# GNN layer with a mixture-of-experts feed-forward on one core: the graph's self-loop moved from TensorE and GpSimd to VectorE in three of four quarters

## Chip, cores and metric

One core of a Trainium2 chip runs the whole program. The metric is the device time in microseconds (us) of one launch; the kernel before was timed in three runs, and one further execution was profiled. TensorE is called PE, VectorE DVE, ScalarE ACT, GpSimd POOL and SyncE SP, as in the profile.

## What is computed

`x` is 2048 x 256, `adj` a 2048 x 2048 symmetric 0/1 matrix. The part that the change touches is the first line of the GNN layer; a routed feed-forward with 8 experts (top 1) and a shared expert follow.

```python
deg = maximum((adj != 0).sum(-1), 1.0)
a_norm = rsqrt(deg) * (adj + eye) * rsqrt(deg)
pooled = a_norm @ xn + xn                   # xn = layernorm(x)
x = x + relu(pooled @ W + b)
# then x = x + experts(layernorm(x)) + gelu(layernorm(x) @ sw1.T) @ sw2.T
```

The kernel uses z = xn @ W. As both factors `rsqrt(deg)` are columns, they scale a row by d = 1/deg of its own node, and a row of the result is relu(d * (A z + z) + z + b).

## The kernel before

The 2048 nodes are 16 tiles of 128 rows (NT), in four quarters q = 0 to 3 of four tiles (QT); all tiles of z are kept in `zz` as a high and a low part of 256 columns each. PE multiplies in a form that rounds its operands, so each operand is split: `a_hi` and `a_lo` of the adjacency, `z` high and low.

**First quarter (t = 0 to 15).** For each tile t PE transposes the normalised rows (`xn_transpose`), computes z (`z_tile`) and, two tiles behind, adds the products of one adjacency block to the four accumulators (`agg_part`). ACT rounds the adjacency block (`adj_high`, L605), copies z into `zz` (L598) and also in full into `norm` (L599); DVE normalises the next group's rows (L812), computes low parts (L820, L826) and counts non-zeros (`count_chunk`, L833 and L836); POOL computes `a_lo` (L447) and adds the bias to `norm` (L456, one 128 x 256 addition a tile, 16 in all, with the wait `z_copied` before each). Then `agg_end(0)` adds the tile's own z by four products with the identity (L1190), and `degrees(0)` gives the sums of the counts.

**Layer's end of quarter q.** DVE takes 1/deg (`inverse_degree`, L884 and L886), `first_products` (L895) forms d * low + norm for four tiles, `finish_gnn` (L902, L906) adds d * agg, with agg copied out of the accumulators by ACT (`copy_sums`, L640), then the relu and the residual, and releases the accumulators (`agg_free`).

**Quarters 1 to 3.** `agg_quarter(q)` has 16 `agg_part`s; four of their `a_hi`/`a_lo` pairs are made in the stage ahead, and the ring of them has four places (AR), so ACT waits for PE (`agg_tile`) and POOL for ACT. In between, DVE works on quarter q-1: statistics, normalise, counts. After quarters 1 and 2 PE runs 16 units of the shared expert on quarter q-1 (`shared_up`, L1275; `shared_down`, L1297 and L1299), with gelu and rounding by ACT (L659, L663) and the low part by POOL (L463). At the beginning of unit 6 `gate_back` transposes the gate's logits back, at the beginning of unit 9 `ranks` counts tokens per expert. In quarter 1 ACT's `shared_piece_high(0)` (L688) waits for `agg_free` of quarter 0, as it writes to its banks, and the rounding of adjacency block 5 is queued behind it on ACT. In quarters 2 and 3 POOL scatters the rows of quarter q-2 to memory (L522) between its last `a_lo` and its first `gel_lo`. The expert steps follow from about 258 us on.

Each engine works through a hand-written order, and semaphores are the only ties between the engines.

Of the kernel before, what the change touches and what calls it, by code (L numbers as in the profile page):

```python
# [16 lines left out]
F32 = mybir.dt.float32  # L17
# [4 lines left out]
ALU = mybir.AluOpType  # L22
# [3 lines left out]
P = 128  # L26
# [4 lines left out]
def gnn_moe(nc, x_in, adj_t, w_in, b_in, gate_t, experts, sw1_t, sw2_t, out):  # L31
# [12 lines left out]
    AR = 4  # L44
# [67 lines left out]
    dinv2 = place("dinv2", [P, QT], F32)  # L112
    logit = place("logit", [P, NT, E], F32)
# [61 lines left out]
    EARLY_RANKS_AT, STD_AT, THIRD_RANKS_AT, XF_AT, GATE_AT, RANKS_AT = 9, 8, 9, 10, 13, 16  # L175
# [6 lines left out]
    with ExitStack() as ctx:  # L182
# [38 lines left out]
        def sem(name):  # L221
            return ctx.enter_context(nc.semaphore(name))
# [25 lines left out]
        bias_added = sem("bias_added")  # L248
# [156 lines left out]
        def _(pool):  # L405
# [44 lines left out]
            def first_lows():  # L450

                pool.wait_ge(bias_loaded, 16)
                for t in range(NT):
                    adj_low(t % (RAW * CJ), t)
                    pool.wait_ge(z_copied, t + 1)
                    pool.tensor_tensor(norm[:, t, :], norm[:, t, :], bias[:], ALU.add).then_inc(bias_added, 1)  # L456
# [82 lines left out]
            pool.wait_ge(agg_sum, NQ)  # L539
# [36 lines left out]
        def _(act):  # L576
# [59 lines left out]
            def copy_sums(q):  # L636

                act.wait_ge(agg_sum, q + 1)
                for it in range(QT):
                    act.activation(agg[:, it, :], acc(q, it)[:, 0:D], ACT.Copy).then_inc(agg_copied, 1)  # L640
# [140 lines left out]
        def _(dve):  # L781
# [46 lines left out]

            def count_chunk(q, r, loads, n, first):
# [58 lines left out]
            def first_products(q):  # L888

                dve.wait_ge(dinv_ok, q + 1)  # L890
                dve.wait_ge(bias_added, (q + 1) * QT)
# [102 lines left out]
            for q in range(1, NQ):  # L994
# [9 lines left out]
                normalize(NQ + q - 1, group(q - 1))  # L1004
                if q == 1:
                    shared_pieces(2, 4)
# [132 lines left out]
        def _(pe):  # L1139
# [30 lines left out]
            def agg_part(q, j, s, n, first=False):  # L1170
# [3 lines left out]
                for it in range(QT):  # L1174
# [4 lines left out]
                    if first and q >= 2 and it == 2:  # L1179
# [4 lines left out]
                                    start=False, stop=False)  # L1184
# [29 lines left out]
            for t in range(NT - 2, NT):  # L1214
                pe.wait_ge(z_ok, t + 1)
                agg_part(0, t, t % AR, t)
            degrees(0)
            pe.wait_ge(z_copied, NT)
            agg_end(0)

            def agg_quarter(q):
# [6 lines left out]
                for j in range(TURN, NT):  # L1228
                    agg_part(q, j, j % AR, q * NT + j)
                agg_end(q)  # L1230
# [50 lines left out]
            def shared_down(m):  # L1281
                hq, ib = m // NI, m % NI
                if ib == 0 and hq % 2:

                    pe.wait_ge(agg_free, QT * min(hq // 2 + 2, NQ))
                    pe.wait_ge(rank_read, min(hq // 2 + 1, NQ - 1))
# [42 lines left out]
            for q in range(1, NQ):  # L1329
# [5 lines left out]
                if q < NQ - 1:  # L1335
                    shared((q - 1) * 2 * NI, 2 * NI, {6: lambda: gate_back(q - 1), EARLY_RANKS_AT: lambda: ranks(q - 1)})
# [112 lines left out]
```

## Time and profile before

| | |
|---|---|
| median of 3 runs | 485.64 us (483.78 to 487.36) |
| the profiled execution | 486.0 us, of which the span from first to last instruction is 484.4 us |
| mean granted TensorE clock | 0.989 |
| PE, DVE, ACT, POOL busy | 92%, 56%, 42%, 69% of the span |
| DVE / POOL busy, 8 to 54 us (first quarter) | 40.2 / 38.0 of 46 us |

The program has three parts in time: the first quarter to 54 us, three aggregations with shared-expert stages between and behind them to 258 us, and the expert steps to the end. A profile's busy share is an average over these; what an edit is worth is read in its own stage.

### The profile page before, as it was taken

To read this page: it belongs to the slowest core of one execution; us is meant where nothing else is said; L and a number is where in the kernel's file an instruction comes from. 1 tells how busy PE (TensorE), PEld (TensorE's weight loads), DVE (VectorE), ACT (ScalarE), POOL (GpSimd) and SP (SyncE) were. 2 spreads that over 40 slices of the span, in tenths; PEclk is the share of its full clock that TensorE was granted. 3 is DMA by queue.
4 is the path that set the end of the run, shared out by engine and by line. 5 is a ranking of instruction groups with operands and counts; after the bars stand their busy time and mean duration, and the time that the engine had idled before them with its cause. 6 is when DMAs were issued, how large, how long until landed. Compare 5 with 4: busy or idle time off the path is not lost.

```text
span 484.4 us, 8954 instructions
## 1 busy us (share of the span) xinstructions
PE 445.1 (92%) x2620; PEld 380.8 (79%) x2621; DVE 270.8 (56%) x549; ACT 203.3 (42%) x449; POOL 336.5 (69%) x309
## 2 busy tenths in 40 slices
PE   5899967999989999979988999999999999999992
PEld 5788845898869878868966888888888888888872
DVE  4998687654974498767773334233433333343330
ACT  3656458464545554574542233222323322232330
POOL 2888947276985799757796467976788579884112
PEclk9999999999999999999998999999999999999998
DMA  7565442201360055568676599997999563644000
GB/s 243 192 210 172 130 129 89 100 1 47 128 216 2 1 167 182 160 217 319 179 225 187 194 393 343 326 339 248 317 326 335 166 244 87 81 61 64 0 1 0
DMA packets 41004, 82.61 MB, mean 171 GB/s; under 512 B 5008, under 2 KB 16656, under 8 KB 38928
## 3 DMA queue, kind: packets, MB, share of 16 engines
q1 hardware_dynamic: 28416, 47.60, 30.1%
q0 software_dynamic: 7536, 29.39, 19.4%
q10 hardware_dynamic: 5024, 5.27, 3.7%
q8 instruction: 15, 0.25, 0.2%
q14 instruction: 13, 0.11, 0.1%
HBM read 74.74 MB, written 8.41 MB: 172 GB/s over the span
## 4 chain that ended last, share of the span: by engine, by line
PE 45%; POOL 19%; issue 9%; DMA 5%; DVE 3%; ACT 3%; SPq 2%; POOLq 1%; ACTq 0%
PE bank L1356 19%; POOL a_lo L447 10%; PE bank L1383 7%; POOL ering L493 5%; PE bank L1275 4%; PE bank L1297 4%; PE bank L1384 4%; DMA ering<-in_experts 3%; PE bank L1369 3%; POOL sorted_x L522 2%; PE bank L1299 2%; DMA eraw<-in_experts 2%; POOL gel_lo L463 2%; SPq L378 1%; ACT a_hi L605 1%
## 5 line engine op out<-in xcount | busy, mean ns | idle before, releaser
L1356 PE MATMUL bank<-ering,xsT_hi 128*128 x368 | 121.6, 402 | 1.9 <-POOL ering L493 1.8
L447 POOL TENSOR_TENSOR a_lo<-araw,a_hi 128x512 fp32r<-128x512 f32 x64 | 97.0, 1533 | 27.7 <-ACT a_hi L605 27.6
L1181 PE MATMUL bank<-zz,a_hi 128*128 128x512 f32 (+1 forms) x256 | 93.0, 402 | 9.8 <-POOL a_lo L447 9.6
L1100 DVE SCALAR_TENSOR_TENSOR hid<-bank,xs,sil 128x512 f32<-128x512 f32 x46 | 34.5, 751 | 92.5 <-ACT sil L740 90.5
L1356 PEld LDWEIGHTS bank<-ering,xsT_hi 128*128 128x128 f32 x368 | 69.9, 190 | 17.5 <-issue 2.7
L493 POOL TENSOR_TENSOR ering<-eraw,ering 128x512 fp32r<-128x512 f32 x40 | 51.9, 1317 | 29.7 <-DMA ering<-in_experts 20.1
L1356 PE MATMUL bank<-ering,xsT_lo 128*128 x184 | 72.4, 393 | 0.0
L1183 PE MATMUL bank<-zz,a_lo 128*128 128x256 f32 (+1 forms) x256 | 71.7, 280 | 0.0
L740 ACT ACTIVATE sil<-bank 128x512 f32<-128x512 f32 x46 | 27.5, 598 | 101.4 <-PE bank L1356 99.3
L1383 PE MATMUL bank<-ering,hidT_hi 128*128 x184 | 67.4, 406 | 1.2 <-DVE hidT_lo L1108 1.2
L1181 PEld LDWEIGHTS bank<-zz,a_hi 128*128 128x128 f32 x256 | 48.0, 188 | 24.2 <-issue 11.7
L493 POOL TENSOR_TENSOR ering<-eraw_more,ering 128x512 fp32r<-128x512 f32 x48 | 60.7, 1297 | 8.1 <-PE bank L1142 4.1
L463 POOL TENSOR_TENSOR gel_lo<-gel,gel_hi 128x256 fp32r<-128x256 f32 x58 | 43.2, 747 | 29.4 <-ACT gel_hi L663 28.8
L570 POOL DMA_INDIRECT out<-y_rows,row_token x23 | 35.9, 1560 | 35.7 <-DVE y_rows L1116 30.3
L1297 PE MATMUL bank<-sw_r,gel_hi 128*128 128x512 f32 x128 | 48.6, 402 | 6.4 <-POOL gel_lo L463 4.9
L1384 PE MATMUL bank<-ering,hidT_lo 128*128 x184 | 51.5, 280 | 0.0
L605 ACT ACTIVATE a_hi<-araw 128x512 fp32r<-128x512 f32 x64 | 39.9, 626 | 22.8 <-PE bank L1183 22.7
L836 DVE SCALAR_TENSOR_TENSOR count<-araw,count 128x1024 bf16<-128x1024 f32 x28 | 48.7, 1740 | 1.3
L1183 PEld LDWEIGHTS bank<-zz,a_lo 128*128 128x128 f32 x256 | 48.4, 189 | 0.0
L1383 PEld LDWEIGHTS bank<-ering,hidT_hi 128*128 128x128 f32 x184 | 34.6, 188 | 8.6 <-issue 1.4
L1356 PEld LDWEIGHTS bank<-ering,xsT_lo 128*128 128x128 f32 x184 | 35.1, 191 | 7.0
L1275 PE MATMUL bank<-xfT_hi,sw_hi 128*128 128x256 f32 x128 | 37.5, 293 | 1.1 <-ACT gel L659 1.1
(156 smaller groups left out, 826.7 us busy)
## 6 DMA issues: line engine op xcount, KB each, us to landing
araw<-in_adj_t SPq DMA_DIRECT2D x32, 512.0 KB, 3.9
eraw<-in_experts SPq DMA_DIRECT2D x48, 256.0 KB, 5.0
ering<-in_experts POOLq DMA_DIRECT2D x8, 1536.0 KB, 9.0
eraw_more<-in_experts SPq DMA_DIRECT2D x48, 256.0 KB, 5.9
ering<-in_experts POOLq DMA_DIRECT2D x8, 1024.0 KB, 6.7
ering<-in_experts POOLq DMA_DIRECT2D x8, 512.0 KB, 4.8
xs<-sorted_x ACTq DMA_DIRECT2D x20, 129.0 KB, 4.7
resid<-in_x SPq DMA_DIRECT2D x4, 512.0 KB, 9.2
```

The costliest lines, as they stand in the source:

```text
L447: pool.tensor_tensor(a_lo[:, u % AR, :], araw[:, u // CJ, u % CJ, :], a_hi[:, u % AR, :].bitcast(F32), ALU.subtract).then_inc(adj_lo_ok, 1)
L463: pool.tensor_tensor(gel_lo[:, u, :], gel[:, u, :], gel_hi[:, u, :].bitcast(F32), ALU.subtract).then_inc(sh_lo, 1)
L493: pool.tensor_tensor(ering[:, slot, 1, c * ECW:(c + 1) * ECW], raw, ering[:, slot, 0, c * ECW:(c + 1) * ECW].bitcast(F32), ALU.subtract).t ...
L605: act.activation(a_hi[:, u % AR, :], araw[:, u // CJ, u % CJ, :], ACT.Copy).then_inc(adj_hi_ok, 1)
L836: dve.scalar_tensor_tensor(into, araw[:, r, :, :], 0.0, into, ALU.not_equal, ALU.add).then_inc(adj_counted, CJ)
L1181: pe.matmul(acc(q, it)[:, :], a_hi[:, s, it * P:(it + 1) * P], zt, start=first, stop=False)
L1183: ins = pe.matmul(acc(q, it)[:, 0:D], a_lo[:, s, it * P:(it + 1) * P], zt[:, 0:D], start=False, stop=False)
L1275: ins = pe.matmul(up_bank(m)[:, 0:HALF], w[:, k, ib * P:(ib + 1) * P], a[:, q % 2, k, half * HALF:(half + 1) * HALF], start=n == 0, stop=n ...
L1297: pe.matmul(shared_bank(hq, k)[:, :], gel_hi[:, m % 2, k * P:(k + 1) * P], sw2_r[:, ib, :, :].rearrange("p h d -> p (h d)"), start=ib == 0 ...
L1356: ins = pe.matmul(bank[2 * w + h][:, :], a[:, k, :], ering[:, bass.ds(slot, 1), part, at:at + BANK].rearrange("p a n -> p (a n)"), start=n ...
L1383: pe.matmul(bank[6][:, :], hidT_hi[:, k, :], w2, start=k == 0, stop=False)
L1384: ins = pe.matmul(bank[6][:, 0:D], hidT_lo[:, k, :], ering[:, bass.ds(slot, 1), 0, W2AT + k * D:W2AT + (k + 1) * D].rearrange("p a n -> p ...
```

## The change

- For quarters 0 to 2 the four identity products are gone; the last `agg_part` closes the accumulation instead, and ACT's `copy_sums` waits for that (`agg_tile`) and not for `agg_sum`. Quarter 3 keeps them.
- POOL's 16 bias additions are gone, and with them its waits for `z_copied` and `bias_loaded`.
- For quarters 0 to 2 DVE, behind 1/deg and ahead of `first_products`, computes `self_part` = d + 1 (128 x 4), waits, and replaces `norm` by norm * self_part + bias (four operations of 128 x 256, all operands in SBUF), and waits again.
- For quarter 3 DVE adds the bias (`add_bias`, four operations of 128 x 256) in the middle of its counts, behind the normalisation.
- `gate_back` of quarters 0 and 1 comes one unit later (6 to 7), `ranks` too (9 to 10); `shared_down` waits for `rank_read` in only one case, where the bank is the same.

```diff
@@ GpSimd
             def first_lows():
-                pool.wait_ge(bias_loaded, 16)
                 for t in range(NT):
                     adj_low(t % (RAW * CJ), t)
-                    pool.wait_ge(z_copied, t + 1)
-                    pool.tensor_tensor(norm[:, t, :], norm[:, t, :], bias[:], ALU.add).then_inc(bias_added, 1)
...
-            pool.wait_ge(agg_sum, NQ)
+            pool.wait_ge(agg_sum, 1)
@@ ScalarE, copy_sums
-                act.wait_ge(agg_sum, q + 1)
+                if q < NQ - 1:
+                    act.wait_ge(agg_tile, (q + 1) * NT)
+                else:
+                    act.wait_ge(agg_sum, 1)
@@ VectorE
+            def add_bias(q):
+                dve.wait_ge(bias_loaded, 16)
+                dve.wait_ge(z_copied, (q + 1) * QT)
+                for t in group(q):
+                    chained(dve.tensor_tensor(norm[:, t, :], norm[:, t, :], bias[:], ALU.add))
...
             def first_products(q):
                 dve.wait_ge(dinv_ok, q + 1)
-                dve.wait_ge(bias_added, (q + 1) * QT)
+                if q < NQ - 1:
+                    dve.wait_ge(bias_loaded, 16)
+                    dve.wait_ge(z_copied, (q + 1) * QT)
+                    chained(dve.tensor_scalar(self_part[:], dinv2[:], 1.0, None, ALU.add))
+                    settle()
+                    for it, t in enumerate(group(q)):
+                        chained(dve.scalar_tensor_tensor(norm[:, t, :], norm[:, t, :], self_part[:, it:it + 1],
+                                                         bias[:], ALU.mult, ALU.add))
+                settle()
...
                 normalize(NQ + q - 1, group(q - 1))
+                if q == NQ - 1:
+                    add_bias(q)
@@ TensorE
-                agg_part(0, t, t % AR, t)
+                agg_part(0, t, t % AR, t, last=t == NT - 1)
             degrees(0)
-            pe.wait_ge(z_copied, NT)
-            agg_end(0)
...
-                agg_end(q)
+                if q == NQ - 1:
+                    agg_end(q)
...
-                    pe.wait_ge(rank_read, min(hq // 2 + 1, NQ - 1))
+                    if hq == 2 * NQ - 3:
+                        pe.wait_ge(rank_read, NQ - 1)
...
-                    shared((q - 1) * 2 * NI, 2 * NI, {6: lambda: gate_back(q - 1), EARLY_RANKS_AT: lambda: ranks(q - 1)})
+                    shared((q - 1) * 2 * NI, 2 * NI, {7: lambda: gate_back(q - 1), EARLY_RANKS_AT: lambda: ranks(q - 1)})
```

## Rows read from the trace of the kernel before

**Rows 1.** Waits, 7 to 54 us: engine line waited for: total us, times, longest
```profile
PE bank L1142 <- DVE rows L812: 5.2, 4, 1.8
```

**Rows 2.** Waits, 54 to 88 us
```profile
ACT bank L688 <- DVE resid L906: 3.3, 1, 3.3
PE bank L1181 <- POOL a_lo L447: 7.5, 5, 2.8
```

**Rows 3.** Timelines of PE: start, us, what, xcount [idle before]
```profile
87.49 1.09 PE L1190 MATMUL bank<-zz,ident_r 128*128 128x512 f32 x4
88.42 0.40 PE L1251 MATMUL bank<-xfT_hi,gate_r 128*16 128x512 f32 x1
```

**Rows 4.** Timelines of ACT, DVE, POOL, PE inside the first quarter
```profile
25.72 0.62 ACT L605 ACTIVATE a_hi<-araw 128x512 fp32r<-128x512 f32 x1
...
25.16 1.30 DVE L836 SCALAR_TENSOR_TENSOR count<-araw,count 128x1024 bf16<-128x1024 f32 x1
...
26.91 2.16 DVE L812 TENSOR_SCALAR rows<-resid,mv,rstd 128x256 f32<-128x256 f32 x2
...
25.34 1.62 POOL L456 TENSOR_TENSOR rows<-rows,bias 128x256 f32<-128x256 f32 x1
26.92 1.26 POOL L447 TENSOR_TENSOR a_lo<-araw,a_hi 128x512 fp32r<-128x512 f32 x1
...
28.39 0.44 PE L1142 MATMUL bank<-ident,rows 128*128 128x128 f32 x2 [0.97 <-DVE rows L812]
```

**Rows 5.** Timelines at the first quarter's end: DVE, POOL, ACT
```profile
50.53 2.02 DVE L836 SCALAR_TENSOR_TENSOR count<-araw,count 128x1024 bf16<-128x1024 f32 x1
...
54.16 0.69 DVE L833 TENSOR_SCALAR count<-araw 128x1024 bf16<-128x1024 f32 x1
55.43 1.67 DVE L895 SCALAR_TENSOR_TENSOR bank<-bank,dinv,rows 128x256 f32<-128x256 f32 x4 [0.59 <-ACT agg L640]
...
53.01 6.73 POOL L447 TENSOR_TENSOR a_lo<-araw,a_hi 128x512 fp32r<-128x512 f32 x5
...
56.37 0.63 ACT L605 ACTIVATE a_hi<-araw 128x512 fp32r<-128x512 f32 x1 [0.15 <-PE bank L1183]
```

**Rows 6.** Groups of DVE by line and form: xcount, busy us, mean ns
```profile
L1091 DVE TENSOR_TENSOR gel_lo<-gel,gel_hi 128x256 fp32r<-128x256 f32 x6 | 7.7, 1303 | 3.9 <-PE bank L1299 3.6 <-ACT gel_hi L663 0.2
```

**Rows 7.** Timelines of POOL and DVE around quarter 2's end, and PE behind it
```profile
136.10 3.43 DVE L836 SCALAR_TENSOR_TENSOR count<-araw,count 128x1024 bf16<-128x1024 f32 x2
...
138.62 1.93 POOL L522 DMA_INDIRECT sorted_x<-rows,pos  x1 [0.18 <-issue]
142.15 0.97 POOL L522 DMA_INDIRECT sorted_x<-rows,pos  x1 [0.30 <-issue]
144.43 0.73 POOL L463 TENSOR_TENSOR gel_lo<-gel,gel_hi 128x256 fp32r<-128x256 f32 x1
...
145.30 0.47 PE L1297 MATMUL bank<-sw_r,gel_hi 128*128 128x512 f32 x1 [0.76 <-POOL gel_lo L463]
```

**Rows 8.** Timelines of quarter 3: DVE, POOL, PE
```profile
177.31 5.07 DVE L812 TENSOR_SCALAR rows<-resid,mv,rstd 128x256 f32<-128x256 f32 x4
188.12 4.43 DVE L836 SCALAR_TENSOR_TENSOR count<-araw,count 128x1024 bf16<-128x1024 f32 x2
...
183.49 7.98 POOL L447 TENSOR_TENSOR a_lo<-araw,a_hi 128x512 fp32r<-128x512 f32 x4
...
198.16 0.47 PE L1297 MATMUL bank<-sw_r,gel_hi 128*128 128x512 f32 x1 [0.58 <-POOL gel_lo L463]
```

**Rows 9.** Timeline of shared units: POOL's first, PE's transposes back, DVE's logits
```profile
91.47 1.45 POOL L463 TENSOR_TENSOR gel_lo<-gel,gel_hi 128x256 fp32r<-128x256 f32 x2 [6.91 <-ACT gel_hi L663]
...
93.94 1.42 DVE L906 SCALAR_TENSOR_TENSOR resid<-bank,resid 128x256 f32<-128x256 f32 x4
97.97 0.19 DVE L930 COPY logit<-bank 128x32 f32<-128x32 f32 x1 [2.62 <-PE bank L1261]
115.03 0.75 DVE L938 TENSOR_TENSOR resid<-bank,resid 128x256 f32<-128x256 f32 x2 [6.84 <-PE bank L1299]
```

More of the change, by code:

```diff
@@ L112, in gnn_moe @@
     dinv2 = place("dinv2", [P, QT], F32)
+    self_part = place("self_part", [P, QT], F32)
     logit = place("logit", [P, NT, E], F32)
@@ L173, in gnn_moe @@
     LAST = (NQ - 2) * 2 * NI
-    EARLY_RANKS_AT, STD_AT, THIRD_RANKS_AT, XF_AT, GATE_AT, RANKS_AT = 9, 8, 9, 10, 13, 16
+    EARLY_RANKS_AT, STD_AT, THIRD_RANKS_AT, XF_AT, GATE_AT, RANKS_AT = 10, 8, 9, 10, 13, 16
     LATE_TANH_AT = 16
@@ L247, in gnn_moe @@
         z_copied = sem("z_copied")
-        bias_added = sem("bias_added")
         adj_hi_ok = sem("adj_hi_ok")
@@ L1168, in z_tile, with agg_part @@
                 ins.then_inc(z_ps, 1)
-            def agg_part(q, j, s, n, first=False):
+            def agg_part(q, j, s, n, first=False, last=False):
                 pe.wait_ge(adj_lo_ok, n + 1)
@@ L1183, in agg_part @@
                     ins = pe.matmul(acc(q, it)[:, 0:D], a_lo[:, s, it * P:(it + 1) * P], zt[:, 0:D],
-                                    start=False, stop=False)
+                                    start=False, stop=last)
                 ins.then_inc(agg_tile, 1)
@@ L1228, in agg_quarter @@
                 for j in range(TURN, NT):
-                    agg_part(q, j, j % AR, q * NT + j)
-                agg_end(q)
+                    agg_part(q, j, j % AR, q * NT + j, last=j == NT - 1 and q < NQ - 1)
+                if q == NQ - 1:
+                    agg_end(q)
             def xf_transposes(q):
```

## The prediction, made from the rows above before the changed kernel was run

> **What bounds the kernel now.** I read the page first, then the waits of each stage, then the timelines of the engines at the places that the change touches. PE is busy for 92% of the span, but that is no licence to count every PE instruction removed as time won: at each place it has to be seen who comes last.
>
> In the first quarter PE runs without a gap except behind DVE's normalisation: four waits, 5.2 us in all, one of them (1.4 us) the start-up [rows 1]. The other three are one at each group of tiles. The reason is not DVE's work but its meeting with POOL: the two operations of L812 take 2.16 us at 26.91 us, and PE's transposes wait 0.97 us for them [rows 4]. Their start coincides with POOL's a_lo (26.92, 1.26 us), and the first is finished only when that has gone by. DVE operations that read and write SBUF alone and POOL operations exclude each other here; it also works the other way round, as POOL's bias addition at 25.34 takes 1.62 us beside DVE's L836 [rows 4], though its shortest is half of that.
>
> Between the first quarter's end and quarter 1 the order changes. ACT waits 3.3 us for DVE's last step of the layer's end (L906) before it may write its bank, and PE then waits five times, 7.5 us in all, for a_lo, which is behind ACT [rows 2]. So from 54 to about 79 us the bound is DVE's layer's end and the pieces behind it, and PE has time to spare. From quarter 1's end PE is the bound again: POOL has been idle for 6.91 us when the first unit's low part arrives [rows 9]. At the end of quarters 2 and 3 POOL is last: a_lo, four scatters, the first gel_lo, and PE waits 0.76 and 0.58 us for it [rows 7, 8].
>
> **Identity products.** Four of them hold PE for 88.42 - 87.49 = 0.93 us [rows 3]. Three quarters lose them:
> - Quarter 0: they stand ahead of quarter 1's products, where PE waits later anyway [rows 2]. Worth 0. Only DVE's wait of 0.59 us for the copied sums goes, and that is used up below.
> - Quarter 1: PE is the bound, 0.93 us won. Against that the new DVE operations, ending near 91.2 us, meet POOL's first gel_lo (91.47, which moves ahead to 90.5): one hold of 0.3 us may come in its way, half of it counted. Net -0.8 us.
> - Quarter 2: PE arrives 0.93 us sooner and waits 1.7 instead of 0.76 us for gel_lo, since POOL goes from a_lo to the scatters to gel_lo without PE [rows 7]. Won: 0. The new DVE operations (142.1 to 143.8 in the place of L895) now lie beside the third and fourth scatter. The first scatter took 1.93 us where the third took 0.97, and ended when L836 did, at 139.5 [rows 7]: a DVE operation with two operands in SBUF holds up a scatter. L836 holds for some 1.1 us, the new ones for a quarter of that, so I count 0.3 us, bounds 0 and 1.1 (all four held up in turn).
>
> On that hold-up the Trainium skill, "SBUF — State Buffer", in the part that explains its diagram of the ports and the warning on GpSimd-issued DMAs below it, is narrower: it blames DVE operations in a two-port performance mode for keeping GpSimd from writing descriptors, and lets operations with two SBUF inputs collide only with a GpSimd operation that reads SBUF. By it quarter 2 would cost 0 instead of 0.3 us; the row of the first scatter speaks for the larger.
>
> **Bias additions off POOL, first quarter.** Sixteen additions go. POOL is not the bound there, so their own time is not the gain; the gain is what PE's three waits lose. At 26.9 us a_lo could start once a_hi is there (25.72 + 0.62 = 26.34) and L836 is done (26.46), and starts at 26.92 only as the bias addition held POOL: 0.46 us sooner [rows 4]. L812 ends sooner by as much, and PE's wait of 0.97 falls to 0.5. The third group repeats this pattern; in the first a_hi itself is ready only as the addition ends. So 2 x 0.46 = 0.9 us. Bounds: 0 (another meeting takes its place) and 3.8 us (all three waits gone).
>
> **The layer's end of quarter 0.** This is the large term. Before: L833 to 54.85, 1/deg being there, L895 from 55.43 [rows 5]. After: a 128 x 4 operation, a wait, four of 128 x 256, a wait, then L895. With nobody in the way that is 0.2 + 1.4 (L906's four of 128 x 256 in 1.42 us [rows 9]) + 0.1 = 1.7 us from 54.85, so L895 at 56.55, 1.1 us later than before: the lower bound.
>
> But POOL is not idle. It has five a_lo's from 53.01 to 59.74 [rows 5]. Without the additions the first can start as L836 (on DVE from 50.53, some 1.1 us of work in its 2.02 [rows 5]) lets it, at about 51.6; the next follow at 52.9 and 54.1. When DVE comes with the new work, at 54.9, there are still the third, fourth and fifth, the last with its a_hi at 56.4 to 57.0 [rows 5]. Where both have work they take strict turns: L812's four operations took 5.07 us beside a_lo's [rows 8], 1.27 us each, which is one a_lo [rows 4]. The row of the same kind and size as the new operations, L1091, averages 1303 ns beside POOL [rows 6]. So: third a_lo to 56.0, the small operation, fourth to 57.4, first large one 57.7, fifth to 59.0, the other three to 59.9, L895 at 60.0: 4.5 us later. I take 4.0, near the upper end, since the row that is nearest says so, and a little off for the chance that one a_lo falls in the gap. Bounds 1.1 and 4.5. All of it goes on to ACT's L688 and DVE's counts and, through them, to PE at 79 us [rows 2]. The cover that hides the same work in quarters 1 and 2 is PE's shared units: DVE's chain ends at 95.4 us and is next wanted by the transposes back, which DVE awaits at 97.97 [rows 9].
>
> **The transposes back and the ranks, one unit later.** PE issues the same instructions. The chain's end moves from 95.4 by -0.93 + 1.7 to about 96.1, or 96.9 with one POOL operation in between; their old place (done at 97.97 [rows 9], half a microsecond for themselves, 0.93 sooner: 96.6) would have been just missed, the new one is 1.4 us later. What is queued behind on DVE (choice, ranks, two additions) ends 1.4 us later, at about 109; the next thing that needs DVE is at 115.03 after a wait of 6.84 [rows 9]. The waits for rank_read that go did not bind. All together 0; without the slack of 6.8 us it would be 1.4 a quarter.
>
> **Bias in quarter 3 by DVE.** Four operations more between L812 and four L836s, all in turns with a_lo: 0.3 + 1.27 us each, so DVE is 6.3 us later at first. But the same a_lo's then need not be waited for by the L836s: the last two L836s took 2.2 us each because of POOL [rows 8], alone 1.3 [rows 4]. POOL, held for 0.3 instead of 1.1 us each time, ends its a_lo's at 189.65 in the place of 191.47 [rows 8]. L836 follows at 189.65, 190.8, then the low parts of the transposed rows to 193.1, and the last two to about 195.4. PE's products end at about 192.1 + 0.93, its gate at 194.05, and its degrees wait from there to 195.4. Yet PE's first L1297 then waits less for POOL (0.58 before) and comes at 198.1 against 198.16 [rows 8]. Net 0, bounds -0.6 (PE alone sets it) and +2.9 (if the scatters hold up the L836s as the L836s hold up them).
>
> **Sum.** -0.9 + 4.0 - 0.8 + 0.3 + 0 = +2.6 us. What comes after 198 us is a chain through PE, the ring of experts and PE again, so it moves as a whole. The profiled execution took 486.0 us (span 484.4 and 1.6 around it): 488.6. It lies 0.4 above the median of 485.64, so I give 488.2 us.
>
> **Rivals.**
> 1. *The port is free at quarter 0's end.* POOL, rid of its additions, has its a_lo's behind it when DVE comes. Speaks for it: the last a_hi is made only at 56.4. Against: L836 at 50.53 pushes the run back. The term is 1.1 in the place of 4.0: 485.3 us.
> 2. *Other side: POOL's absence clears the first quarter.* All of PE's three waits go (3.8 us for 0.9) as L812 and a_lo no longer meet, and the layer's end is at its lower bound: 485.64 - 3.8 + 1.1 - 0.8 + 0.3 = 482.4 us. It decides as soon as the first quarter wins more than its end costs. Against: in the first group the two meet with no addition at work.
> 3. *Quarter 3's counts come last.* The four additions push the last L836 past 198, PE's degrees wait for it: +2.9, 491.1 us. It begins to tell when the last count ends behind 195.4.
> 4. *The edits do nothing that counts:* the products removed are waited for elsewhere in quarter 1 too and the layer's end is hidden: 485.6. I keep it with rival 1.
>
> **Chances.** Forecast 0.47, rivals 1 and 4 together 0.25, rival 2 0.13, rival 3 0.15. The range reaches into rivals 2 and 3: 482.3 to 491.0. About 1% (4.9 us) is what a measurement of this kernel can tell from no change. Faster by over 1% (below 480.8) needs rival 2 and more: 0.07. Slower by over 1% (above 490.5) needs rival 3 or all upper bounds: 0.15. Within: 0.78.
>
> **What would show it.** Right: PE's waits behind L812 fall to about 4.3 us in all; the four new operations at quarter 0's end take over 3 us, L906 there ends about 3 us later, ACT's wait for it in front of L688 is above 5 us; PE reaches quarter 1's gate 3 us late and the shared units 2 us late; quarter 2's first L1297 waits some 1.7 us for POOL; quarter 3's last a_lo is sooner, its last L836 later. Wrong: new operations of 0.4 us each at quarter 0's end (rival 1), no idle time before L1142 (rival 2), PE idle in front of L1199 by over 2 us (rival 3).

## The result, and the profile after

The changed kernel took 489.96 us (median of 4 runs, 488.94 to 494.74), the kernel before, on the same chip, 486.04 us (4 runs). The ratio is 1.0105, 95% interval [1.0068, 1.0141]. It goes by means, and one of the four times, 494.74 us, pulls it up: the medians are 3.9 us or 0.81% apart. So the change made the kernel slower by about 1%, and these runs do not tell on which side of 1%. The prediction was 488.2 us (0.5% slower) with "within 1%" at 0.78. The time lies inside its range, but the loss is larger than forecast. The profiled execution took 489.9 us (span 488.3) against the 488.6 of the sum.

Lines moved: of what the prediction names, L833/L836 are now L840/L843, L895 L910, L902 L917, L906 L921, L921 L936, L938 L953, L1142 L1159, L1181 L1198, L1190 L1207, L1199 L1216, L1251 L1267, L1297 L1314, L1356 L1373, L463 L460 and L522 L519. New are `self_part` (L901), the four operations on `norm` (L904) and `add_bias` (L834).

From the page of the changed kernel, its head, busy time and granted clock:

```profile
span 488.3 us, 8935 instructions
...
PE 446.7 (91%) x2608; PEld 381.4 (78%) x2609; DVE 279.6 (57%) x568; ACT 203.4 (42%) x449; POOL 321.5 (66%) x293
...
PEclk9999978999999999999999999999999999999997
```

POOL went from 69% to 66% and PE from 92% to 91%: the engines that the change relieves are less busy, and the kernel is slower. The notch in the clock (7, 8) lies at 61 to 85 us. Waits of the changed kernel, 7 to 54 us and then 54 to 88 us (engine line waited for: total us, times, longest):

```profile
PE bank L1159 <- DVE rows L812: 3.0, 4, 1.0
```
```profile
PE bank L1198 <- POOL a_lo L447: 10.9, 3, 6.7
ACT bank L688 <- DVE resid L921: 8.4, 1, 8.4
```

Against [rows 1] the first quarter's waits fell from 5.2 to 3.0 us. Against [rows 2] ACT waits 8.4 us for DVE in the place of 3.3, and PE has one wait of 6.7 us in the place of several short ones. Timeline of DVE, POOL, ACT and PE at the first quarter's end:

```profile
53.19 1.79 DVE L840 TENSOR_SCALAR count<-araw 128x1024 bf16<-128x1024 f32 x1
54.89 1.25 DVE L901 TENSOR_SCALAR self_part<-dinv 128x4 f32<-128x4 f32 x1
56.18 2.66 DVE L904 SCALAR_TENSOR_TENSOR rows<-rows,self_part,bias 128x256 f32<-128x256 f32 x4
58.88 1.67 DVE L910 SCALAR_TENSOR_TENSOR bank<-bank,dinv,rows 128x256 f32<-128x256 f32 x4
...
62.28 1.42 DVE L921 SCALAR_TENSOR_TENSOR resid<-bank,resid 128x256 f32<-128x256 f32 x4
...
49.72 7.66 POOL L447 TENSOR_TENSOR a_lo<-araw,a_hi 128x512 fp32r<-128x512 f32 x5 [0.57 <-ACT a_hi L602]
...
63.79 0.60 ACT L688 ACTIVATE bank<-sw_raw 128x512 f32<-128x512 f32 x1 [8.41 <-DVE resid L921]
...
66.96 0.79 PE L1198 MATMUL bank<-zz,a_hi 128*128 x1 [6.67 <-POOL a_lo L447]
...
68.41 0.63 PE L1198 MATMUL bank<-zz,a_hi 128*128 x1
```

The count ahead of the new work took 1.79 us in the place of 0.69 [rows 5], an operation on 128 x 4 took 1.25 us, the length of one `a_lo`. POOL's run of `a_lo` ends at 49.72 + 7.66 = 57.38, about when the first of L904's four is done; the others then run at full speed. DVE's last step ends at 63.70 (before 60.25, from the kernel before's L906 at this place). PE, with nothing to do for 6.67 us, comes back at the lower of its two clocks: the product takes 0.63 us, where it took 0.40 before the gap. Granted clock is the third number from the end of a row of these windows of the changed kernel:

```profile
60.00:64.00 4.00, 0.30 (x2) 0.00 (x0) 3.84 (x11) 0.21 (x1) 0.00 (x0) 0.90 0.00 0
64.00:68.00 4.00, 1.04 (x3) 0.95 (x4) 3.96 (x11) 3.02 (x6) 2.17 (x2) 0.50 0.34 98
...
80.00:84.00 4.00, 4.00 (x16) 3.37 (x15) 2.79 (x3) 3.10 (x7) 3.73 (x4) 0.57 0.46 135
```

0.50 is 1.2 of 2.4 GHz. There are two spells of it: one from the end of the gap to about 70 us, and a second from 80.2 to 83.4 us, when PE had work all the time. In the profiled execution of the kernel before all of this stretch is at 1.00. The later quarters, timeline of DVE, POOL and PE (in quarter 1 L904's four take 2.63 us, in quarter 2, with POOL at its scatters, 1.67):

```profile
93.48 0.17 DVE L901 TENSOR_SCALAR self_part<-dinv 128x4 f32<-128x4 f32 x1
93.79 2.63 DVE L904 SCALAR_TENSOR_TENSOR rows<-rows,self_part,bias 128x256 f32<-128x256 f32 x4
...
118.23 0.76 DVE L953 TENSOR_TENSOR resid<-bank,resid 128x256 f32<-128x256 f32 x2 [6.04 <-PE bank L1316]
...
145.60 1.67 DVE L904 SCALAR_TENSOR_TENSOR rows<-rows,self_part,bias 128x256 f32<-128x256 f32 x4
...
145.37 0.97 POOL L519 DMA_INDIRECT sorted_x<-rows,pos  x1 [0.30 <-issue]
146.64 1.08 POOL L519 DMA_INDIRECT sorted_x<-rows,pos  x1 [0.30 <-issue]
...
148.63 0.47 PE L1314 MATMUL bank<-sw_r,gel_hi 128*128 128x512 f32 x1 [1.78 <-POOL gel_lo L460]
...
185.79 5.83 DVE L834 TENSOR_TENSOR rows<-rows,bias 128x256 f32<-128x256 f32 x4
196.34 2.57 DVE L843 SCALAR_TENSOR_TENSOR count<-araw,count 128x1024 bf16<-128x1024 f32 x2
...
196.37 2.03 POOL L519 DMA_INDIRECT sorted_x<-rows,pos  x1 [0.30 <-issue]
...
201.17 1.45 POOL L460 TENSOR_TENSOR gel_lo<-gel,gel_hi 128x256 fp32r<-128x256 f32 x2 [1.41 <-ACT gel_hi L663]
...
198.96 0.35 PE L1216 MATMUL bank<-ones,count 128*128 128x1 bf16 x8 [1.32 <-DVE count L843]
202.04 0.47 PE L1314 MATMUL bank<-sw_r,gel_hi 128*128 128x512 f32 x1 [0.37 <-POOL gel_lo L460]
```

From these rows and the same ones of before, the ledger of the profiled executions (us; a stage runs from the event above to its own):

| event | before | after | behind by | stage | forecast |
|---|---|---|---|---|---|
| PE's degrees of quarter 0 | 53.47 | 52.51 | -0.96 | -0.96 | -0.9 |
| DVE's last step of layer 0 ends | 60.25 | 63.70 | +3.45 | +4.41 | +4.0 |
| first half of quarter 0's shared sums added (L953) | 115.03 | 118.23 | +3.20 | -0.25 | -0.8 |
| the same of quarter 1 | 167.95 | 171.44 | +3.49 | +0.29 | +0.3 |
| first L1314 of quarter 2's shared units | 198.16 | 202.04 | +3.88 | +0.39 | 0 |
| first expert step's transposes | 258.6 | 262.8 | +4.3 | +0.4 | 0 |
| second | 271.9 | 274.8 | +2.8 | -1.5 | 0 |
| last (23rd) | 470.4 | 474.4 | +3.9 | +1.1 | 0 |

Two things at the bottom stand in no term of the prediction. The -1.5 us is the clock: from 258 to 266 us the granted clock is 0.79 in the execution before and 1.00 in the one after. It belongs to the execution and not to the change: of the 17 profiled executions of this study six take 13.4 to 13.5 us from the first to the second step's transposes, at a mean clock of 0.87, and eleven take 11.8 to 11.9 us at 1.00, without regard to their edits. Behind it the lag grows step by step: 15 steps, from the seventh's transposes to the 22nd's, take 141.32 us before and 142.57 after, 9.42 and 9.50 us a step, so some 1.8 us over 22 steps (+1.1 is left, as one step near 310 us was slower in the execution before). No instruction of these steps was changed.

### The profile page after: what moved, and what is told of

Same layout as the page of the kernel before. It is cut to its first block, busy times and chain, and to the rows that moved or that the text cites. A ratio compares the mean times of both kernels' runs of the same rounds, so it can differ in the third digit from the quotient of the medians.

```text
span 488.3 us, 8935 instructions
## 1 busy us (share of the span) xinstructions
PE 446.7 (91%) x2608; PEld 381.4 (78%) x2609; DVE 279.6 (57%) x568; ACT 203.4 (42%) x449; POOL 321.5 (66%) x293
## 4 chain that ended last, share of the span: by engine, by line
PE 55%; POOL 10%; DVE 8%; issue 5%; ACT 3%; SPq 2%; DMA 2%; POOLq 0%; DVEq 0%; ACTq 0%
PE bank L1373 25%; PE bank L1400 9%; POOL a_lo L447 5%; PE bank L1401 4%; PE bank L1291 4%; PE bank L1386 4%; PE bank L1314 4%; DVE count L843 3%; POOL ering L490 2%; PE bank L1316 2%; DMA eraw<-in_experts 2%; POOL gel_lo L460 2%; DVE rows L812 1%; DVE rows L834 1%; POOL sorted_x L519 1%
## 5 line engine op out<-in xcount | busy, mean ns | idle before, releaser
L447 POOL TENSOR_TENSOR a_lo<-araw,a_hi 128x512 fp32r<-128x512 f32 x64 | 95.3, 1507 | 46.1 <-ACT a_hi L602 45.8
L1373 PE MATMUL bank<-ering,xsT_hi 128*128 x368 | 121.5, 401 | 1.6 <-POOL ering L490 1.4
L1198 PE MATMUL bank<-zz,a_hi 128*128 128x512 f32 (+1 forms) x256 | 95.4, 411 | 12.6 <-POOL a_lo L447 12.4
L1373 PEld LDWEIGHTS bank<-ering,xsT_hi 128*128 128x128 f32 x368 | 69.1, 188 | 18.0 <-issue 2.2
L1200 PE MATMUL bank<-zz,a_lo 128*128 128x256 f32 (+1 forms) x256 | 73.0, 285 | 0.0
L1373 PE MATMUL bank<-ering,xsT_lo 128*128 x184 | 72.7, 395 | 0.0
L1198 PEld LDWEIGHTS bank<-zz,a_hi 128*128 128x128 f32 x256 | 49.6, 194 | 26.4 <-issue 13.9
L460 POOL TENSOR_TENSOR gel_lo<-gel,gel_hi 128x256 fp32r<-128x256 f32 x58 | 43.3, 751 | 30.0 <-ACT gel_hi L663 29.3
L1314 PE MATMUL bank<-sw_r,gel_hi 128*128 128x512 f32 x128 | 48.9, 405 | 7.3 <-POOL gel_lo L460 5.7
L1200 PEld LDWEIGHTS bank<-zz,a_lo 128*128 128x128 f32 x256 | 50.0, 195 | 0.0
L602 ACT ACTIVATE a_hi<-araw 128x512 fp32r<-128x512 f32 x64 | 40.0, 626 | 23.8 <-PE bank L1200 23.5
L843 DVE SCALAR_TENSOR_TENSOR count<-araw,count 128x1024 bf16<-128x1024 f32 x28 | 44.4, 1587 | 1.3
L1373 PEld LDWEIGHTS bank<-ering,xsT_lo 128*128 128x128 f32 x184 | 34.6, 188 | 7.6
```

The lines of the kernel that those rows point to most:

```text
L447: pool.tensor_tensor(a_lo[:, u % AR, :], araw[:, u // CJ, u % CJ, :], a_hi[:, u % AR, :].bitcast(F32), ALU.subtract).then_inc(adj_lo_ok, 1)
L460: pool.tensor_tensor(gel_lo[:, u, :], gel[:, u, :], gel_hi[:, u, :].bitcast(F32), ALU.subtract).then_inc(sh_lo, 1)
L602: act.activation(a_hi[:, u % AR, :], araw[:, u // CJ, u % CJ, :], ACT.Copy).then_inc(adj_hi_ok, 1)
L843: dve.scalar_tensor_tensor(into, araw[:, r, :, :], 0.0, into, ALU.not_equal, ALU.add).then_inc(adj_counted, CJ)
L1198: pe.matmul(acc(q, it)[:, :], a_hi[:, s, it * P:(it + 1) * P], zt, start=first, stop=False)
L1200: ins = pe.matmul(acc(q, it)[:, 0:D], a_lo[:, s, it * P:(it + 1) * P], zt[:, 0:D], start=False, stop=last)
```

## The experiments

The main question is what the layer end of quarter 0 costs, then where the missing part comes from. The first group takes the change apart. Ratios are to the kernel before on the same chip.

**Quarter 0 as before.** Identity products and POOL's four additions back in quarter 0 only.

```diff
-                agg_part(0, t, t % AR, t, last=t == NT - 1)
+                agg_part(0, t, t % AR, t)
+            pe.wait_ge(z_copied, NT)
+            agg_end(0)
```

> The changed kernel with quarter 0 put back: its four identity products on TensorE and the four bias additions of its tiles on GpSimd, the other twelve additions still gone, quarters 1 to 3 as changed. Theory 1, the loss is made at quarter 0's layer end (VectorE's last step there 3.45 us later than before, of which 4.4 us is the new work and its turns with GpSimd, less 0.96 us won in the first quarter): it goes, together with TensorE's idle time of 6.67 us and the low clock behind it. Last step of the layer's end 0.4 to 0.9 us sooner than before, device time about 486.0 - 0.7 - 0.9 + 0.3 + 0.4 = 485.1 us. Rival, the loss is spread over all quarters' layer ends and TensorE's clock would fall all the same: at least 488 us.

487.38 us, ratio 1.0038 [1.0017, 1.0060]. DVE's last step of layer 0 ends at 59.60, 0.65 before the kernel before's; counts reach PE at 88.08 (-1.26), quarter 1's sums at 167.04 (-0.91). So the loss of 4.4 us at quarter 0's end is that edit's. But at the end the kernel is 1.7 us behind and not ahead: 15 expert steps take 142.90 us. The 485.1 us expected was missed by 2.3 us, 2.1 of it in the expert stage (from 0.35 us ahead at its first transposes to 1.72 behind at its last), which no edit touched.

**Quarter 0 alone.** The reverse: only quarter 0 has the self-loop on DVE; POOL keeps the additions of the other twelve tiles.

```diff
+                    if t >= QT:
+                        pool.tensor_tensor(norm[:, t, :], norm[:, t, :], bias[:], ALU.add)...
```

> The kernel before with one part of the change alone: self-loop by VectorE in quarter 0, without identity products there and without GpSimd's additions for its four tiles; the other twelve additions stay on GpSimd, quarters 1 to 3, transposes back and ranks as before. Theory 1: VectorE's last step at quarter 0's end comes about 4 us later than before (GpSimd has a backlog and takes its turns), TensorE waits over 5 us and its clock falls, +0.4 us: 486.0 + 4.5 = 490.5 us. Rival: quarter 0 is no more than a third of the loss: below 488 us.

493.98 us, ratio 1.0177 [1.0139, 1.0215], the slowest of all. DVE and POOL at quarter 0's end:

```profile
56.50 4.72 DVE L911 SCALAR_TENSOR_TENSOR rows<-rows,self_part,bias 128x256 f32<-128x256 f32 x4
...
53.48 7.07 POOL L448 TENSOR_TENSOR a_lo<-araw,a_hi 128x512 fp32r<-128x512 f32 x5
```

POOL's backlog lasts to 60.55 here, so nearly all four operations take turns: 4.72 us for what costs 1.67 in quarter 2 (row at 145.60). The price of the edit is the length of POOL's backlog, and removing the additions shortens that: the two edits help each other. It was still 3.5 us above what I expected: layer 0 ends 5.8 us behind, and the slower steps are in it too.

**The self-loop with an operand in PSUM.** In quarter 0 the same sums by twelve operations of which each has an operand in the accumulators, in the place of L901, L904 and L910; more work, but no DVE operation that reads and writes SBUF alone.

```diff
-  chained(dve.scalar_tensor_tensor(low, low, dinv2[:, it:it + 1], norm[:, t, :], ALU.mult, ALU.add))
+  chained(dve.tensor_tensor(low, low, norm[:, t, :], ALU.add))
+  (settle) low = low * dinv2 + norm   (settle) low = low + bias
```

> The changed kernel, in quarter 0 only, with the same sums made by operations that have one operand in PSUM: the accumulator plus z, times 1/deg plus z, plus bias, three passes of four operations at 1.67 us, in the place of self_part, four operations with all operands in SBUF and one pass. By work alone VectorE has more to do: 5.1 us in the place of 0.2 + 1.4 + 1.7 = 3.3. Theory 1 (turns with GpSimd cost 2.4 us of the 5.7 us measured from 54.9 to 60.6): no turns are taken, so L917's successor starts at 60.0 in the place of 60.6 us, 0.5 us sooner. Rival, the time is work and waits of VectorE itself: it starts 1.7 us later, at 62.3.

Timeline of DVE:

```profile
55.13 1.41 DVE L914 TENSOR_TENSOR bank<-bank,rows 128x256 f32<-128x256 f32 x4
56.58 1.67 DVE L921 SCALAR_TENSOR_TENSOR bank<-bank,dinv,rows 128x256 f32<-128x256 f32 x4
...
61.44 1.42 DVE L936 SCALAR_TENSOR_TENSOR resid<-bank,resid 128x256 f32<-128x256 f32 x4
```

Layer 0 ends 62.86 - 52.74 = 10.12 us behind PE's degrees, against 63.70 - 52.51 = 11.19: 1.07 us sooner with four more operations of 128 x 256. With POOL at its `a_lo` all the time, the first four still took 0.35 us each, where L901's 128 x 4 alone took 1.25. So turns with POOL, and not work, set the price. The gain reached PE: behind its last long wait for `a_lo` it starts 25.50 us after its degrees (78.24 - 52.74), in the changed kernel 26.57 (79.08 - 52.51). There it was lost to a longer spell of half clock (7.09 us to the next transposes, in the changed kernel 5.85; see the run that fills the gap). The one time of 492.14 us decides nothing.

**The way back at unit 6 again.**

```diff
-  shared(..., {7: lambda: gate_back(q - 1), EARLY_RANKS_AT: ...})
+  shared(..., {6: lambda: gate_back(q - 1), EARLY_RANKS_AT: ...})
```

> The changed kernel with the transposes back at unit 6 again, one thing undone. VectorE's chain ends at 101.3 us in quarter 1 and at 152.1 in quarter 2; TensorE would reach the transposes at 100.5 and 153.8. So TensorE waits 0.8 us in quarter 1 and nothing in quarter 2: +0.8 us at most, 490.8. Rival, moving them back one unit is what costs (ranks and all behind come later): 1 us less, 489.

492.22 us, ratio 1.0140 [1.0104, 1.0176]. PE's transposes back come 102.23 - 93.10 = 9.13 us behind the degrees; one unit less than the 9.66 of the changed kernel would be 8.25. PE stood 0.83 us for DVE's chain (its row at 102.23), and the lag behind the changed kernel goes from 0.81 us at the degrees to 1.66 at the addition (119.89 against 118.23). So the later place is worth 0.85 us in quarter 1, given the rest of the change: the old one is missed by 0.9 us, not just missed.

**Products to fill PE's gap.** 24 products of a zero operand into quarter 1's accumulators (they add nothing) ahead of the wait of 6.67 us.

```diff
+                if q == 1:
+                    for i in range(24):
+                        pe.matmul(acc(q, i % QT)[:, :], zero_r[:], zz[:, 0, :, :]..., start=False, stop=False)
```

> The changed kernel with 24 products of a zero tile (128 x 512, 0.235 us each, 5.6 us) added to quarter 1's accumulators behind its fifth block, where TensorE waited 6.67 us; they change no sum. Theory 2, the clock: TensorE is kept from the low level, the granted clock between 54 and 88 us goes from 0.85 to 1.00, and the transposes behind block 11 come 0.45 us sooner (84.93 in the changed kernel); the end 0.45 us sooner, 489.5 us. Rival A: the low clock costs nothing, since TensorE waits for the low parts anyway: 0. Rival B: it costs more than 1.5 us. The products may end a little late and delay the sixth block (ready at 66.9 us): up to +0.3.

492.41 us, ratio 1.0145 [1.0074, 1.0215]. The gap is 1.10 us and the granted clock of 54 to 88 us is 0.95 where the changed kernel has 0.85:

```profile
54.00:88.00 34.00, 27.41 (x138) 22.37 (x137) 28.71 (x48) 17.88 (x35) 18.24 (x14) 0.95 0.30 93
```

Still quarter 1's degrees come 39.80 us behind quarter 0's, in the changed kernel 39.78. Nothing came back. The low clock right behind the gap costs nothing, as PE waits for `a_lo` at 72.86 and 79.08 us again. But the run removed only that spell and not the second: behind its last long wait for `a_lo` PE's products take 0.63 us again, from 78.94 to 82.1. What the second spell costs is read from the product behind that wait to PE's next transposes (L1159), in the changed kernel and in the one without the shift (below):

```profile
79.08 0.49 PE L1198 MATMUL bank<-zz,a_hi 128*128 x1 [2.79 <-POOL a_lo L447]
81.47 0.63 PE L1198 MATMUL bank<-zz,a_hi 128*128 x1
84.93 1.04 PE L1159 MATMUL bank<-ident,rows 128*128 128x128 f32 x8
```
```profile
78.17 0.49 PE L1198 MATMUL bank<-zz,a_hi 128*128 x1 [2.78 <-POOL a_lo L447]
81.98 0.50 PE L1198 MATMUL bank<-zz,a_hi 128*128 x1 [0.57 <-POOL a_lo L447]
83.50 1.04 PE L1159 MATMUL bank<-ident,rows 128*128 128x128 f32 x8
```

That is 5.85 against 5.33 us, though the second waits 0.57 us in it. The kernel before has 5.33 as well, the filled one 5.73 (five products at 0.63 us), the one with an operand in PSUM 7.09 and the next one below 7.03 (nine each). So the second spell costs 0.3 to 1.8 us by its length. It is not the change's: three kernels below that have only an unused tile take 5.66, 5.84 and 5.87 us here, with four to six such products.

**Quarter 3's bias in an idle stretch.** The four additions moved to 168 us, where DVE waits for the shared unit.

```diff
-                if q == NQ - 1:
-                    add_bias(q)
...
+                    if q == NQ - 2:
+                        add_bias(NQ - 1)
```

> The changed kernel with quarter 3's four bias additions moved on VectorE to where it waits for TensorE in quarter 2's shared units (6 us idle). Theory 3: quarter 3 costs 0.39 us since the additions (5.83 us in turns with GpSimd) make the last counts late and TensorE's degrees wait for them; they go, the first L1314 of quarter 3 comes 3.5 us after that of the kernel before in the place of 3.88. Device time 489.6 us. Rival, the additions cost nothing and the 0.39 us is the later layer end: 0.

491.34 us, ratio 1.0128 [1.0087, 1.0168]; its profile has the long spell just named and another (0.89 from 145 to 160 us, as in the run with an operand in PSUM), which are not the edit's. PE's wait for the counts (1.32 us) is gone, as expected; but from quarter 1's sums (174.41) to the first down product (205.52) it is 31.11 us, against 30.60 in the changed kernel and 30.21 before. POOL's `a_lo` end 24.6 us behind those sums, in the kernel before 23.5. A kernel below in which only addresses differ has 31.09 us in this stage as well, so the stage has an outcome 0.9 us longer, whatever the edit, and this run alone does not tell what the additions cost. The other runs do. This stage takes 30.56 to 30.65 us in the six kernels with the additions in this place, 30.16 to 30.21 in seven of the eight without them, and 30.36 and 30.35 in the two below that have them in the idle stretch: some 0.4 us where they stand and 0.2 when moved.

**Self-loop on DVE in quarter 1 only,** the other quarters as before, quarters 2 and 3's bias added by DVE where it is idle.

```diff
-                if q < NQ - 1:
+                if q == 1:
```

> The parts that paid, together: quarter 0, 2 and 3 with identity products, quarter 1's self-loop by VectorE, GpSimd's bias additions for quarter 0's tiles alone, those of quarters 2 and 3 by VectorE where it waits for TensorE in the shared units. Against the kernel before: first quarter -0.7, quarter 1 -0.8, quarter 2 0, quarter 3 0: 484.5 us, ratio 0.997. Rival, what a shorter quarter 0 wins is lost in quarter 1 at VectorE's splits: ratio 1.000.

486.6 us, ratio 1.0021 [0.9997, 1.0044]. At the first expert step it is level with the kernel before (+0.2 us), with 15 steps at 142.84 us.

**What lies behind the slower steps.** In the changed kernel and these seven, 15 steps take 142.45 to 142.90 us. All have one new tile, `self_part`, among the small tiles, and everything placed behind it starts 32 bytes further on (544 in the run that fills the gap, which has a zero tile of 512 bytes too). The next kernels are the kernel *before* with an unused tile: no instruction differs.

```diff
     dinv2 = place("dinv2", [P, QT], F32)
+    unused = place("unused", [P, QT], F32)          # 32 bytes a partition
```

> The kernel before with nothing changed but an unused tile of 32 bytes a partition where the changed kernel places self_part, so that all tiles behind it (ering, the high and low parts of hid, sw1, sw2, zz, a_hi, a_lo) begin 32 bytes later, no longer at multiples of 64. Theory 4, place: in every kernel with self_part an expert step takes 9.50 us in the place of 9.42, its 24 products of L1356 coming at 232.5 ns in the place of 228, whatever else is changed. Then this kernel has 9.50 us steps too: 17 to 22 steps by 0.085 = 1.5 to 1.9 us, 487.4 us, ratio 1.0035. Rival, the slower steps come from the order of instructions or from the chip the others ran on: steps of 9.42 us, ratio 1.000.

> The same with an unused tile of 64 bytes: the tiles behind it move twice as far but begin at multiples of 64 again. Theory 4 in its narrow form (the remainder by 64 counts): steps of 9.42 us, ratio 1.000. Rival (any move, or the remainder by 128, counts): 9.50 us and 1.0035.

> The kernel before with an unused tile of 128 bytes a partition, in the place where those of 32 and 64 bytes stood. No instruction is changed. With 32 and 64 bytes the steps of the expert stage went from 9.42 to 9.50 us each (+1.3 to +1.5 us from the first to the last). Theory 'the remainder of the start address by 128 counts': the large tiles keep the remainder that they had in the kernel before, so the steps take 9.42 us, the offset to the kernel before stays level over the 17 steps, and the time is that of the kernel before (ratio 1.000). Rival 'any move away from the exact place of before counts, or the distance between tiles': steps of 9.50 us and 1.3 us more at the end (ratio 1.003). In every case the tiles behind the unused one all move by the same amount, so distances among them are unchanged.

Three further kernels tell what about the address counts. In the first the unused 128 bytes lie ahead of all tiles; in the second right ahead of `ering` (and `zz`, `a_hi` and others that share its space), with all other tiles in place; in the third there are 1024 bytes in the first place.

> The kernel before with an unused tile of 128 bytes a partition ahead of all tiles: every address moves by 128 bytes, every distance between two tiles stays. No instruction is changed. Theory 'address': expert steps of 9.50 us, +1.3 us from the first step to the last, ratio about 1.003. Rival 'distance between the stationary tile (xsT) and the streamed ring': steps of 9.42 us, ratio 1.000.

> The kernel before with an unused tile of 128 bytes right ahead of the ring of expert weights: only the ring and the tiles that share its space (zz, araw, a_hi, a_lo and what follows) move; the small tiles, sw1, hid, hidT and eraw stay. Theory 'the ring's own place': steps of 9.50 us, ratio 1.003. Rival 'one of the tiles ahead of it': steps of 9.42 us, ratio 1.000.

> The kernel before with an unused tile of 1024 bytes in the place where those of 32, 64 and 128 bytes stood. Theory 'a remainder by 256, 512 or 1024 bytes counts': steps of 9.42 us again, ratio 1.000. Rival 'the place itself' (a boundary in the memory, or the distance): steps of 9.50 us, ratio 1.003.

| kernel before, with | 15 steps | ratio |
|---|---|---|
| nothing | 141.32 | 1 |
| 32 bytes | 142.70 | 1.0034 [1.0013, 1.0054] |
| 64 bytes | 142.57 | 1.0016 [0.9991, 1.0041] |
| 128 bytes | 142.82 | 1.0054 [1.0033, 1.0076] |
| 128 bytes, ahead of the ring alone | 142.52 | 1.0025 [1.0001, 1.0048] |
| 128 bytes, ahead of all tiles | 141.21 | 0.9966 [0.9949, 0.9983] |
| 1024 bytes | 141.23 | 1.0018 [0.9996, 1.0040] |

The steps' time has two values and nothing between: 141.2 to 141.4 us and 142.45 to 142.9 in the 17 profiled executions. All tiles moved together leave it alone, so it is no address by itself, but a distance between tiles; 1024 bytes leave it alone too, so the distance counts by its remainder. Groups of PE's products of the expert stage (330 to 460 us), in the kernel before, with 128 bytes ahead of the ring, with 128 ahead of all, and with 1024:

```profile
L1356 PE MATMUL bank<-ering,xsT_lo 128*128 x112 | 43.6, 389 | 0.0
```
```profile
L1357 PE MATMUL bank<-ering,xsT_lo 128*128 x112 | 44.3, 395 | 0.0
L1384 PE MATMUL bank<-ering,hidT_hi 128*128 x107 | 39.3, 404 | 0.0
```
```profile
L1357 PE MATMUL bank<-ering,xsT_lo 128*128 x110 | 42.9, 390 | 0.0
```
```profile
L1357 PE MATMUL bank<-ering,xsT_lo 128*128 x112 | 43.6, 390 | 0.0
```

The products that hold `xsT` and stream the ring take longer: the 24 of a step take 5.60 us (median) in the kernel before and 5.68 to 5.70 in every kernel with slow steps. Those that hold `hidT` do not (406 ns before, 404 with the ring moved; the 16 of a step take 2.86 to 2.92 us, without order). The shared units of quarter 0's rows show it apart from the ring, though faintly: from their first down product to the addition they take 22.68 us before, 22.82 in the changed kernel, 22.74 to 22.88 with 32, 64 or 128 bytes, 22.68 with all tiles moved, and 22.66 with only the ring moved, where their own operands stayed. So distance to the ring is what counts, and as it is the products that hold `xsT` that stretch, the pair of held and streamed tile is the likely one. That is argued: no run moved `xsT` alone, the run that moved the ring moved it against `hidT` too, without effect on those products, and other engines fill the ring while PE streams it. Times of whole launches show the same less sharply: the four kernels with slow steps average 1.0032 (1.6 us), the two moved ones with fast steps 0.9992. That one of these is 0.9966 is not explained by its steps and stays open. The narrower guesses on the way, a remainder by 64 and then by 128, fell with the runs of 64 and 128 bytes.

**The change without the shift.** `self_part` placed behind the ring, nothing else.

```diff
-    self_part = place("self_part", [P, QT], F32)
     logit = ...
     ering = place("ering", [P, 2, 2, WCOL], F32R)
+    self_part = place("self_part", [P, QT], F32)
```

> The changed kernel with self_part placed behind ering, so that every other tile is where the kernel before has it. Theory 4: expert steps of 9.42 us again, shared units 0.01 us shorter, 1.6 to 2.0 us less than the changed kernel: 488.1 us, ratio 1.0065, which is what the layer ends alone cost. Rival: no difference, 489.96.

488.7 us, ratio 1.0048 [1.0032, 1.0065], against 1.0105 with the shift. 15 steps take 141.22 us. It is the change as the prediction pictured it, and its stages in the profiled executions are: degrees of quarter 0 at -1.87, layer 0 +4.40, quarter 1 -0.78, quarter 2 +0.10, quarter 3 +0.35, at the end +2.1 us.

**The best of both.** Self-loop on DVE in quarter 1 only, bias of quarters 2 and 3 by DVE where it is idle, `self_part` behind the ring.

> The best combination so far (identity products in quarters 0, 2 and 3, quarter 1 by VectorE, four bias additions on GpSimd, the others by VectorE where it waits for TensorE in the shared units; ratio 1.0021 with self_part in its place) with self_part behind ering. Theory 4: 1.6 to 2.0 us less, ratio 0.998, the first kernel not slower than the one before. Rival: 1.002 as before.

483.9 us (12 runs), ratio 0.9956 [0.9935, 0.9978]: faster than both. Quarter 1's degrees come 1.88 us before those of the kernel before (87.46), and 1.1 us are left at 197.05. Against the same edits with the shift (1.0021) it wins 0.65%, about twice what the steps explain; these are different chips and executions, and the rest stays open.

## Why the prediction missed

**First quarter, -0.9: right.** -0.96 in the profiled pair. The end of this quarter varies between executions: seven kernels with all sixteen additions have their degrees at 53.26 to 54.68 (mean 53.69), nine without twelve or all of them at 51.60 to 53.19 (mean 52.44), a gain of 1.2 us. At the second and third group PE's wait fell from 0.97 to 0.53 and from 1.01 to 0.52 us, as worked out. The waits behind L812 fell further in all (3.0, not 4.3 us), as those at the start and the first group fell too, which PE did not turn into time.

**Layer 0, +4.0: mechanism right, size short by 0.4.** The working came to 4.5 and I marked it down for an `a_lo` that might fall in a gap. Measured 4.41. POOL's run of five ended at 57.4 and not at 59.0, so one large operation less took a turn; but the count ahead of them (1.79 for 0.69 us), which I had left out, took one more, and DVE's wait of 0.59 us went as said. The PSUM run shows the turns as the cause, the two runs on quarter 0 show the price. "Four new operations over 3 us" was missed at 2.66 (with L901 it is 3.91); "ACT's wait above 5 us" holds at 8.4.

**Quarter 1, -0.8: -0.78 in the kernel without the shift, -0.25 in the changed kernel.** 0.14 is the shared units (22.82 us in the place of 22.68). 0.4 us lies ahead of the degrees (39.78 us behind quarter 0's, 39.35 without the shift) and is the second spell of half clock, 0.5 us from 79.08 to 84.93. The gap of 6.67 us, which I had not foreseen either, is not its price: the kernel without the shift has the same gap (6.65) and no second spell. That this spell falls in one execution and not in another is luck for the -0.78. That the signs named "PE 3 us late at the gate" (91.36 against 88.42) came true was no proof of the term.

**Quarter 2, +0.3: the number right, its make-up half.** PE's wait for `gel_lo` rose to 1.78 (1.7 said): the identity products win nothing there. The fourth scatter was held for 0.11 us (1.08 for 0.97) and the third not at all beside L904; all of it delays the first `gel_lo` by 0.12 us. The rest, 0.17, is for the greater part gone in the kernel without the shift, whose stage is at +0.10. The Trainium skill, "SBUF — State Buffer", in the part that explains its diagram, would have given 0 for the hold-up, and at L904 it is nearer than my 0.3. But quarter 3's scatter beside L843, which has two operands in SBUF as well, took 2.03 us. The rule of the Trainium skill covers that only if the scatter, which takes its positions from the SBUF tile `pos`, counts as an instruction that reads SBUF; no run here separates this.

**Quarter 3, 0: missed by 0.39.** The additions took 5.83 us (6.3 said), the last `a_lo` came sooner, the last count later, at 198.91. Counted from the stage's start that is just the 195.4 of the working, the point where rival 3 begins to tell: PE's degrees waited 1.32 us for it. Behind them the first down product came after 3.08 us in the place of 3.28, waiting for `gel_hi` and no longer for a scatter. So rival 3's mechanism was there at a tenth of its price; and the stage's lengths with and without the additions (30.6 against 30.2 us, see the run that moved them) bear it out. Those six kernels also share quarter 2's self-loop on DVE, but it is done some 19 us before the stage begins.

**The step that failed: "What comes after 198 us is a chain ... so it moves as a whole".** It does not: its products stretch. 0.083 us more on each of 22 steps is 1.8 us, and some 0.3 us of quarters 1 and 2 above may belong to it too; the launches of the four shifted kernels put it at 1.6 us. No term held it. Without it the change measures 488.7 us and 1.0048, within 1% and beside the 488.2 forecast; with it the ratio is 1.0105. The new tile stands in the code, but I priced instructions only. Of the 0.57% (2.8 us) between these two ratios, or 1.3 us between the medians, the shift explains up to 2 us; the intervals are too wide for more. That the kernel without the shift comes so near to the forecast is in part luck: in its profile the first quarter wins 1.0 us more than said, and layer 0 and quarter 3 lose 0.4 and 0.35 us more.

Rival 1 (port free, layer end 1.1) fell with the row at 54.89, rival 2 (first quarter wins 3.8) with the ledger's first line, rival 4 (nothing counts) with both of them and with the 0.78 us of quarter 1.

## What to carry to other kernels

Before moving SBUF-only work to DVE at a place that somebody waits for, look at how much work POOL has queued there: each such DVE operation, however small, cost one of POOL's here, until the backlog was over, and those with an operand in PSUM did not. With the chain off the path (quarter 1) the same edit wins the products that it removes; so ask it quarter by quarter, not for the loop. And when a change adds a tile, place it behind everything that PE streams, or run the kernel before with an unused tile of that size beside it, before any time is put down to instructions.

## What the runs showed that I had not expected

- PE's products that stream the ring depend on its distance to the tiles ahead of it, by a remainder: 32, 64 or 128 bytes more (and 544, with other edits) cost 0.08 to 0.1 us on a step of 9.42 us, 1024 bytes nothing. Which remainder counts, and whether the held tile `xsT` is the other end of the distance, was not tried. The Trainium skill, "SBUF — State Buffer", section "Operand start alignment", makes a multiple of the element's size the condition for a legal start; every tile here starts at a multiple of 32 bytes, and the times still differ.
- A DVE operation on 128 x 4 took 1.25 us beside POOL and 0.17 in quarter 1: the turn costs, not the size.
- After 6.67 us without work PE's product took 0.63 in the place of 0.40 us. That cost nothing, as PE then waited for `a_lo` anyhow. A second spell at 80.2 to 83.4 us, which other executions have in other lengths or not at all, cost 0.5 us, and filling the gap did not remove it.
- A spell of half clock behind 258 us comes in six of 17 executions and is worth about 1.5 us, more than most terms of this study; a difference at the end of a single profile needs its stage named.
